# Message layers of a graph network: pairs on PE in twos, eleven picked columns, and an interleaved preparation

**Profiler page.** How to read it: one execution, slowest core, us unless ns; L and a number is a source line. 1 busy time by engine, 2 the same in 40 slices (tenths; PEclk the granted TensorE clock), 3 DMA queues, 4 the chain that set the end, 5 groups by cost and what they waited for, 6 DMA issues and landing times.

```text
span 8139.4 us, 155997 instructions
## 1 busy us (share of the span) xinstructions
PE 6510.2 (80%) x55617; PEld 4630.6 (57%) x55617; DVE 6162.3 (76%) x10190; ACT 2986.0 (37%) x4164; POOL 5540.3 (68%) x5155
## 2 busy tenths in 40 slices
PE   0399699799979979997999688677758888888882
PEld 0266599677767767776777677566633333333330
DVE  4644288588968968886888466455559999999997
ACT  0265200388767867885886100000001111111110
POOL 1377577677667767776776577677767777777771
PEclk9999799799989989998999666678879999898995
DMA  3254222233333333333333122211114444444442
GB/s 136 62 161 152 76 71 73 64 108 110 101 87 113 109 86 106 107 106 85 107 106 102 49 54 52 43 31 30 29 46 158 180 161 174 167 166 175 160 181 103
DMA packets 367602, 852.05 MB, mean 105 GB/s; under 512 B 180755, under 2 KB 282663, under 8 KB 330445
## 3 DMA queue, kind: packets, MB, share of 16 engines
q1 hardware_dynamic: 200109, 733.50, 24.8%
q0 software_dynamic: 162864, 63.51, 6.2%
q10 hardware_dynamic: 4464, 52.82, 1.6%
HBM read 393.01 MB, written 456.18 MB: 104 GB/s over the span
## 4 chain that ended last, share of the span: by engine, by line
DVE 24%; issue 22%; POOL 19%; ACT 14%; PE 12%; DMA 7%; DVEq 1%; ACTq 1%; SPq 0%; POOLq 0%
POOL arena L703 16%; PE ps L1041 7%; ACT arena L792 5%; ACT arena L787 5%; DVE arena L1795 4%; DVE arena L1824 4%; ACT ps L860 4%; DMA arena<-pick_index 3%; PE ps L1083 3%; POOL arena L716 3%; DVE arena L1838 3%; DVE arena L1815 2%; ACT arena L855 1%; DVE arena L1626 1%; DMA arena<-dst_rows,arena 1%
## 5 line engine op out<-in xcount | busy, mean ns | idle before, releaser
L703 POOL DMA_INDIRECT arena<-table,index x2759 | 2722.2, 987 | 1124.4 <-issue 812.0
L1041 PEld LDWEIGHTS ps<-arena 128*128 128x128 bf16 x40920 | 2133.7, 103 | 337.2 <-issue 88.5
L1041 PE MATMUL ps<-arena 128*128 128x80 bf16 (+1 forms) x40920 | 2234.2, 216 | 113.1 <-DVE arena L1491 79.7
L1083 PE MATMUL ps<-kW3s,arena 128*128 128x256 f32 x6448 | 1815.4, 404 | 107.4 <-ACT ps L860 56.2
L735 POOL DMA_INDIRECT arena<-table,index x806 | 1411.2, 1751 | 283.7 <-issue 247.9
L1083 PEld LDWEIGHTS ps<-kW3s,arena 128*128 128x128 f32 x6448 | 1093.5, 189 | 430.6 <-ACT ps L860 184.8
L1626 DVE TENSOR_TENSOR arena<-ps,arena 128x512 f32<-128x512 f32 x1612 | 1095.3, 686 | 237.3 <-PE ps L1083 234.5
L703 POOL DMA_INDIRECT arena<-rel,index x961 | 1008.4, 1049 | 377.0 <-issue 279.0
L787 ACT ACTIVATE arena<-arena,neg_lanes 128x1280 bf16<-128x1280 f16 x620 | 837.5, 1352 | 1015.2 <-DMA arena<-pick_index 976.4
L1228 PE MATMUL ps<-arena 128*128 128x512 f32 x1612 | 855.4, 688 | 339.4 <-DVE arena L1784 285.6
L1633 DVE TENSOR_REDUCE arena<-arena 128x32 f32<-128x512 f32 x1612 | 1080.5, 677 | 0.0
(11 more groups left out here) (298 smaller groups left out, 5941.1 us busy)
## 6 DMA issues: line engine op xcount, KB each, us to landing
arena<-h_dram SPq DMA_DIRECT2D x124, 1664.0 KB
sum_rows<-arena SPq DMA_DIRECT2D x62, 3328.0 KB, 10.5
peak_rows<-arena SPq DMA_DIRECT2D x62, 1664.0 KB, 17.1
arena<-table,index POOLq DMA_INDIRECT x3565, 5.6
h_dram<-arena ACTq DMA_DIRECT2D x31, 1664.0 KB
arena<-pick_index SPq DMA_DIRECT2D x124, 320.0 KB
sums<-arena SPq DMA_DIRECT2D x186, 208.0 KB
sums<-arena SPq DMA_DIRECT2D x62, 416.0 KB
```

The lines of the kernel that those rows point to most:

```text
L703: nc.gpsimd.indirect_dma_start(r[:, u * C:(u + 1) * C], None, tables[st], bass.IndirectOffsetOnAxis(index[:, s, u:u + 1], 0))\
L1041: mm = nc.tensor.matmul(to, hot[s][:, near, c * P:(c + 1) * P], part[:, near, :], start=(near == 0 and q == 0), stop=(near == NEAR - 1 and ...
L1083: m = nc.tensor.matmul(ps[:, b, j * CC:(j + 1) * CC], h2s[s][:, (2 * i + j) * P:(2 * i + j + 1) * P], kW3s[:, :], start=False, stop=(j == ...
```

**Starting point.**

| what | value |
|---|---|
| time, median of 3 | 8150.31 us (8145.44 to 8150.56) |
| profiled execution | 8141.28 us, span 8139.4 us, mean granted TensorE clock 0.887 |
| busy share of the span | PE 80%, DVE 76%, POOL 68%, PEld 57%, ACT 37% |
| stretch 2400 to 2800 us, inside message layers: busy | PE 381.64, DVE 358.43, ACT 323.97, POOL 294.66 of 400 us, clock 1.00 |
| stretch 0 to 300 us, preparation: busy | DVE 188.12, POOL 35.21, PE 13.29 of 300 us |
| copies of one-hot relations on DVE (L1430) | 13.3 us in all |

**Computes.**

```python
def _L1_gnn_ref(nodes, edge_attr, kW1, kb1, kW2, kb2, kW3, kb3, root_W, root_b, edge_index):
    def _kernel_net(edge_attr, kW1, kb1, kW2, kb2, kW3, kb3):
        h = jax.nn.gelu(edge_attr @ kW1 + kb1)
        h = jax.nn.gelu(h @ kW2 + kb2)
        return h @ kW3 + kb3
    src, dst = (edge_index[0], edge_index[1])
    w = _kernel_net(edge_attr, kW1, kb1, kW2, kb2, kW3, kb3).reshape(-1, LATENT, LATENT)   # LATENT = 16
    ...
    for i in range(DEPTH):                                                                  # DEPTH = 4
        msg = jnp.einsum('ei,eio->eo', nodes[src], w)
        agg = jax.ops.segment_sum(msg, dst, num_segments=n) * inv_deg
        nodes = jax.nn.gelu(agg + nodes @ root_W[i] + root_b[i])
    return nodes
...
x = _layernorm(x + _L0_gnn_ref(x, edge_index, ...))   # two graph convolutions
x = _layernorm(x + _L1_gnn_ref(x, edge_attr_6, ...))
x = _layernorm(x + _L2_gnn_ref(x, edge_index, edge_type_8, ...))   # two relational layers
x = _layernorm(x + _L3_gnn_ref(x, edge_attr_16, ...))   # attention
```

**Modification.** In the message layers 11 columns are picked instead of 10 (groups of 6 and 5), so POOL fetches 15. ACT puts the bias of 11 pairs (2 to 12), PE that of 2. The last of the five one-hot steps is made by DVE in one instruction, at the start of its chunk. PE takes two picked columns, then the f32 products of two pairs. In the preparation the row gathers have a ring of four buffers instead of two, the work on relations stands between them, casts and copies go to ACT, and waits for loads are split. The diff, cut to its core:

```diff
+ROW_RING = 4
-PICK.update({f"nnconv{i}": (10, 2) for i in range(DEPTH)})
+PICK.update({f"nnconv{i}": (11, 2) for i in range(DEPTH)})
-OWN_BIAS = (0, 1, 2, 3)
+OWN_BIAS = (0, 1)
 ACT_BIAS = [i for i in range(PAIRS) if i not in OWN_BIAS]
+        def hots_of(st):
+            return NEAR - 1 if STAGES[st][2] == "mlp" else NEAR
 # SP, chunk of a stage
-                        sp.wait_ge(hot_made, k * NEAR + NEAR * NCH * st)
+                        if kind != "mlp":
+                            sp.wait_ge(hot_made, k * NEAR + hots_before(st))
+                        elif known(k) and k < 2:
+                            sp.wait_ge(hot_made, k * hots_of(st) + hots_before(st))
+                            sp.wait_ge(last_hot_made, k + NCH * (st - 2))
...
                     if kind == "mlp":
                         if not known(k) or k >= 2:
                             sp.wait_ge(w_ready, k * PAIRS + (NCH * PAIRS * (st - 2) - PAIRS))
...
                     if more:
                         load_pick(k + 1, 1 - s)
 # POOL, preparation
             for t in range(NT + 1):
-                if t >= 2:
-                    pool.wait_ge(pre_pe2, t - 1)
-                nc.gpsimd.indirect_dma_start(edge_rows[t % 2][:, :], None, dst_rows,
+                if t >= ROW_RING:
+                    pool.wait_ge(pre_pe2, t - ROW_RING + 1)
+                nc.gpsimd.indirect_dma_start(edge_rows[t % ROW_RING][:, :], None, dst_rows,
 # ACT, preparation
+            for i in range(3):
+                if i:
+                    act.wait_ge(ea_less, i)
+                nc.scalar.activation(ea_p[i], ea_all, ACT.Copy).then_inc(ea_split, 1)
...
+            for r in range(REL):
+                act.wait_ge(rel_found, r + 1)
+                nc.scalar.activation(rel_hot_sb..., relf[r]..., ACT.Copy).then_inc(relhot_made, 1)
 # ACT, chunk of a message layer
                 def chunk(k, s):
                     ahead = hots(st, k + 2, s) if not known(k) or k + 2 < NCH else iter(())
                     next(ahead, None)
                     for n, i in enumerate(ACT_BIAS):
                         bias_out(k, s, i)
-                        if n == 3 and (not known(k) or k >= 1):
+                        if n == 5 and (not known(k) or k >= 1):
                             rows_out(k - 1, 1 - s)
-                        else:
+                        elif n % 3 != 2:
                             next(ahead, None)
                     for _ in ahead:
                         pass
 # PE, chunk of a message layer
-                        for i in range(PAIRS):
-                            third(k, k * PAIRS + i, W_BANKS[ring(W_RING, s, i)], s, i)
-                            if PAIRS - len(tiles) <= i:
-                                tiles[i - (PAIRS - len(tiles))]()
+                        for i0 in range(0, PAIRS, 2):
+                            two_pairs = range(i0, min(i0 + 2, PAIRS))
+                            if i0:
+                                for go in tiles[i0 - 2:i0]:
+                                    go()
+                            for i in two_pairs:
+                                if i in OWN_BIAS:
+                                    own_bias(k * PAIRS + i, W_BANKS[ring(W_RING, s, i)], s, i)
+                            for i in two_pairs:
+                                third(k, W_BANKS[ring(W_RING, s, i)], s, i)
 # DVE, preparation
+            for t in range(NT + 1):
+                dve.wait_ge(pre_gather[t % ROW_RING], 16 * (t // ROW_RING + 1))
...
+                v.tensor_scalar(hits, edge_rows[t % ROW_RING], want[:, t:t + 1], 0.0, ALU.is_lt, ALU.add,
+                                accum_out=lower[:, t:t + 1]).then_inc(pre_pe2, 1)
+                if t < REL:
+                    count_relation(t)
...
+                if REL < t <= 2 * REL:
+                    weigh_relation(t - REL - 1)
 # DVE, chunk of a stage
+            def make_last_hot(st, k, s):
+                m, groups = PICK[STAGES[st][0]]
+                dve.wait_ge(pick_loaded[s], ...)
+                dve.wait_ge(picked, ...)
+                v.tensor_scalar(hot[s][:, NEAR - 1, 0:m * P], pick_in[s][:, 0:m * P], lanes[:, NEAR - 1:NEAR], None,
+                                ALU.is_equal).then_inc(last_hot_made, 1)
                 def chunk(k, s):
                     if kind in ("plain", "weighted") and (not known(k) or k + 2 < NCH):
                         make_hot(st, k + 2, s)
+                    if kind == "mlp" and (not known(k) or k + 2 < NCH):
+                        make_last_hot(st, k + 2, s)
                     body(k, s)
```

More of the change, by code:

```diff
@@ L41 @@
 R3 = 3
+ROW_RING = 4
+FIRST_LOADS = 6
 N3 = COLS // J3
@@ L268, in build @@
         nextsame = carve(P, COLS)
-        shared = at[0]
         ea_all = carve(P, EDIM * COLS); ea_p = [carve(P, EDIM * COLS, dt=BF16) for _ in range(3)]
[L271 to L274, removed]
         after = at[0]
-        at[0] = after - 9 * COLS
+        at[0] = after - 3 * (EDIM * COLS // 2)
         rel_hot_sb = carve(P, NCH * RP, REL, dt=BF16)
-        assert at[0] <= after - COLS
+        assert at[0] <= after
         at[0] = after
@@ L287, in build @@
         node_row = carve(P, N + 1)
-        edge_rows = [carve(NP, COLS) for _ in range(2)]
+        edge_rows = [carve(NP, COLS) for _ in range(ROW_RING)]
         hits = carve(NP, COLS); hits_n = carve(P, N + 1)
@@ L305, in build @@
         prevlast_row = carve(P, P); wholerow = carve(P, P)
+        relf = [ea_all[:, r * COLS:(r + 1) * COLS] for r in range(EDIM)] + [iota_n[:, r * COLS:(r + 1) * COLS].bitcast(F32) for r in range(2)]
+        relsum = [iota_n[:, 2 * COLS:3 * COLS].bitcast(F32)] + [hits_n[:, r * COLS:(r + 1) * COLS] for r in range(3)] \
+            + [dsti[:, :].bitcast(F32), typei[:, :].bitcast(F32), srcTi[:, :].bitcast(F32), idxf]
+        back = far
         at[0] = 0
@@ L371, in build @@
         sifted = sem("sifted"); edge_sifted = sem("edge_sifted"); RW2_turned = sem("RW2_turned")
-        hot_made = sem("hot_made"); picked = sem("picked"); masked = sem("masked"); kept_rows = sem("kept_rows")
+        hot_made = sem("hot_made"); last_hot_made = sem("last_hot_made"); banks_opened = sem("banks_opened"); picked = sem("picked"); masked = sem("masked"); kept_rows = sem("kept_rows")
         h2_stored = [sem(f"h2_stored{s}") for s in range(2)]; h2_loaded = [sem(f"h2_loaded{s}") for s in range(2)]
-        pre_dma = sem("pre_dma"); pick_stored = sem("pick_stored"); pre_gather = [sem("pre_gather0"), sem("pre_gather1")]
-        ea_split = sem("ea_split"); ea_stored = [sem(f"ea_stored{i}") for i in range(3)]; kW1_split = sem("kW1_split"); kW1_laid = sem("kW1_laid")
+        pre_dma = sem("pre_dma"); pick_stored = sem("pick_stored"); pre_gather = [sem(f"pre_gather{s}") for s in range(ROW_RING)]
+        ea_split = sem("ea_split"); ea_less = sem("ea_less"); rel_found = sem("rel_found"); first_loaded = sem("first_loaded"); dst_stored = sem("dst_stored"); next_loaded = sem("next_loaded"); ea_stored = [sem(f"ea_stored{i}") for i in range(3)]; kW1_split = sem("kW1_split"); kW1_laid = sem("kW1_laid")
         nexti_cleared = sem("nexti_cleared"); kb3_split = sem("kb3_split"); dstf_made = sem("dstf_made")
@@ L435, in pick_groups, with hots_before @@
             m, groups = PICK[STAGES[st][0]]
-            per = m // groups
-            return [(g, CH - m + g * per, per, (2 if STAGES[st][2] == "mlp" else 0) + g) for g in range(groups)]
+            per = -(-m // groups)
+            return [(g, CH - m + g * per, min(per, m - g * per), (2 if STAGES[st][2] == "mlp" else 0) + g) for g in range(groups)]
+        def hots_of(st):
+            return NEAR - 1 if STAGES[st][2] == "mlp" else NEAR
+        def hots_before(st):
+            return NCH * sum(hots_of(i) for i in range(st))
         def groups_before(st):
@@ L467, in _ @@
         def _(sp):
-            for to, frm in LOADS:
+            for to, frm in LOADS[:FIRST_LOADS]:
+                sp.dma_start(to, frm).then_inc(first_loaded, 16)
+            for to, frm in LOADS[FIRST_LOADS:]:
                 sp.dma_start(to, frm).then_inc(loaded, 16)
+            sp.wait_ge(dstf_made, 1)
+            sp.dma_start(dst_rows, dstf[:, :]).then_inc(dst_stored, 16)
             sp.wait_ge(nexti_cleared, 1)
-            sp.dma_start(nexti[0:P - 1, :], ends[0:1, 1:P].rearrange("a p -> p a")).then_inc(pre_dma, 16)
+            sp.dma_start(nexti[0:P - 1, :], ends[0:1, 1:P].rearrange("a p -> p a")).then_inc(next_loaded, 16)
             sp.wait_ge(kb3_split, 1)
@@ L499, in _ @@
             sp.dma_start(pick_index.rearrange("(p j) -> p j", p=P), pick_f16).then_inc(pick_stored, 16)
-            sp.wait_ge(pre_dma, 16 * 9)
+            sp.wait_ge(pre_dma, 16 * 7)
             sp.wait_ge(relhot_made, REL)
@@ L524, in _ @@
                         sp.dma_start(index[:, s, :], idx_v[:, s, :]).then_inc(index_loaded[s], 16)
-                    sp.wait_ge(hot_made, NEAR * NCH * st)
```

(145 more changed lines are left out.)

7 lines of the change are left out of this document (2 added, 5 removed).

**Forecast.** It took the message loop as bound by the late list request, PE stalling over 4 us and a chunk taking 25.0 us; 8150 + 335 - 85 = 8400 us. It predicted 8390 us, between 8240 and 8510.

**Effect.** Change in run time: +3.6%.

The changed kernel takes 8455.87 us, the kernel before 8148.77 us in the same runs: the ratio is 1.0363, 95% interval 1.0332 to 1.0395.

A forecast was written before the change was run, and what follows sets the result against it.

The forecast's parts named there:

- Its sum: Whole kernel: 8150 us before, plus 335 us in message layers, minus 85 us in preparation, gives 8400 us.
- Main cause: Message layers: late list request, only two PE-bias pairs to cover it; PE stalls over 4 us a chunk, +335 us.
- The sum inside a chunk: Message-layer chunk: pair 2 waits about 7.4 us, pair 3 a further 1.9, nine pairs at 1.62; ends near 25 us.
- Order in twos: PE in message layers: taking pairs in twos saves changes between bf16 and f32; no separate size given.
- the strongest way to a faster kernel: Message loop: costly mixed bf16/f32 work lets twos win back the stall, loop stays 22 us; 8065 us; faster given 0.12.
- Preparation: Before the layers: four buffers and interleaved relation work mostly hide 82.4 us of gather waits; casts leave DVE; -85 us.

**Why the prediction came out right, and where its terms did not.**

The prediction was 8390 us, 3.0% slower, with 8240 to 8510 as its range; 8455.87 us were measured. Its sum gave 8400 us, and for the 10 us between it has no reason.

**Main cause, foreseen.** It was said that a message layer is a loop through the list of picked columns: SP asks for the list only when PE has finished the last pair of the chunk before, ACT starts only when the list is there, and PE bridges the time with pairs whose bias it makes itself; with two such pairs instead of four PE would stall, and ACT would have more to do before its last bias. Moving the bias of two pairs from PE to ACT inside this loop is what made the kernel slower. PE stalled 3.3 us ahead of pair 2, ACT's work from the list to its last bias grew from 15.4 to 17.2 us, as forecast, and the four layers took 340 us more (+335 had been forecast). With PE's four own pairs put back alone the layers took 2970 us, as before the change (2965), and the kernel 8111.61 us. With the list asked for before SP's wait, and the rest of the change kept, the layers took 2859 us instead of 3305 and the kernel 7998.91 us.

**How the cost of a chunk divides** was worked out from the traces and not shown by a run. ACT's 17.2 us and the 6.65 us that passed before the change from the end of its last bias to its next start make 23.8 us. So ACT's longer work explains about 1.8 of the 2.7 to 3.4 us that a chunk grew by, and PE, which ends still later, the rest.

**The sum inside a chunk: right in total, wrong in two parts.** PE's end was put at 25.0 us, and the mean over 26 chunks of a layer was 24.4 to 25.2. A pair with its column had been put at 1.62 us, read from a stretch in which ACT's biases set PE's pace: the chain of waits there runs through ACT. PE needs 1.44 us in twos and 1.48 one by one. For the nine pairs still to come that would have brought PE's end to about 23.4 us, so that ACT, put at 23.9 us, would have set the loop. What filled the gap was not foreseen: after its stall PE ran at a granted clock of 0.50, 1.2 GHz, for up to 6 us, and 30 picked products took 2.00 us instead of 1.07. That puts PE's end back by about 1 us in some chunks and 2 in others. That the two errors nearly cancelled was luck. The Trainium skill, "TensorE: Matmul & The Clock Gate", section on HAM oscillation, describes such a loop: a wait for a transfer lets the clock fall, and every turn begins cold. The trace agrees: from 2500 to 2600 us the clock fell to 0.50 after the stall of every chunk, and with the list asked for earlier it stayed at 1.00 from 2400 to 2600 us.

**Order in twos.** It was given little weight, as only saving changes of type, and the strongest way to a faster kernel was that these changes are dear. They are not: with the pairs one by one again the kernel took 8475.06 us, 28 us more than the changed kernel's 8447.23.

**Preparation, mis-sized.** -85 us were forecast and -111 us came. Waits of DVE for gathered rows fell from 82.4 to 7.3 us, so by 75; casts and copies that left DVE cut its busy time by 22 us (191.09 us of 306.99 to 168.78 of 195.65); and most of the remaining 14 us are shorter waits for the first loads. These parts are read from the two traces; no run takes them singly.

**A term left out.** 78 us were lost in the last stages, in code that nobody touched. DVE's attention loop idled for 4 to 6 us at a turn, 82.4 us in all instead of 6.1, without a wait that the profile shows, while the queue that carries instructions moved 144 packets instead of 58. With DVE's program moved on so that the loop lies 256 instructions behind its old place, the 82.4 us became 6.1, the packets 60 and the kernel 85 us faster. In the two runs with fast layers the waits stayed, at 81.4 and 83.2 us, so the layers do not cause them. The loss hangs on where the loop lies in the program. The 26 us that preparation gained beyond the forecast offset a third of these 78; that the time still fell into the range is owed to the range's width and not to a term of the sum.

**What to carry to other kernels.**

When work is moved from one engine to another, look first at what it covered, and whether the other engine's idle time is free. Four cheap pairs on PE bridged a transfer, and moving two of them to ACT cost 335 us. ACT idled 4.3 us a chunk, but that idle time was part of the loop: the list, ACT's work up to its last bias, PE's last pair and the next list followed each other. The better cure was not to add cover but to ask earlier: the list did not depend on the wait that SP had in front of it, and with the request moved the same change is worth 1.8% instead of costing 3.6%. A pace read from a busy stretch is a bound only if nothing else sets it there.

**What the runs showed of the hardware that was not expected.**

A loop of DVE that no edit touched became 4 to 6 us slower a turn when 52 instructions were added ahead of it, and recovered when 204 more made it 256. The Trainium skill, "Runtime: NRT & Kernel Launch", section "Instruction fetch mechanics", says that most engines hold two blocks of 256 instructions at a time, and that a branch taken to an instruction outside these has to wait until its block has been fetched; the packets on the instruction queue (58, 144, 60) and the idle time at the head of the loop agree with that. Which block was missing the trace does not show.

TensorE's clock made a short stall dearer than its length: after 3.3 us of idling PE ended 1 to 2 us later still, by the working above, because it ran at a granted clock of 0.50. And halving the changes between f32 and bf16 products saved PE only 0.04 us a pair.
